# Expert routing, its VectorE work and the attention's weight splits moved into the first attention batch

**Profiler page.** How to read it: one execution, slowest core, us unless ns; L and a number is a source line. 1 busy time by engine, 2 the same in 40 slices (tenths; PEclk the granted TensorE clock), 3 DMA queues, 4 the chain that set the end, 5 groups by cost and what they waited for, 6 DMA issues and landing times.

```text
span 1791.0 us, 40571 instructions
## 1 busy us (share of the span) xinstructions
PE 1634.1 (91%) x10806; PEld 1384.4 (77%) x10806; DVE 1202.3 (67%) x3663; ACT 1075.9 (60%) x2791; POOL 827.8 (46%) x670
## 2 busy tenths in 40 slices
PE   5824799999999999999999999899999999999999
PEld 5823577777777777777777777689999999999987
DVE  7868586877767866767777678445555555555567
ACT  2322475775675756747756657466666666666652
POOL 0043342342432423424424334167777777777760
PEclk9966899999999999999999999999999999999999
DMA  7984443433434333434334343479999999998895
GB/s 285 369 302 83 108 129 97 117 118 113 145 107 123 119 106 104 127 97 139 105 116 139 101 123 108 138 151 182 189 183 196 194 174 198 210 174 162 138 249 188
DMA packets 192226, 277.91 MB, mean 155 GB/s; under 512 B 37304, under 2 KB 133695, under 8 KB 189444
## 3 DMA queue, kind: packets, MB, share of 16 engines
q0 software_dynamic: 60352, 92.59, 23.8%
q1 hardware_dynamic: 76708, 117.20, 23.2%
q10 hardware_dynamic: 54944, 65.52, 12.5%
HBM read 123.93 MB, written 131.76 MB: 143 GB/s over the span
## 4 chain that ended last, share of the span: by engine, by line
PE 60%; DVE 11%; issue 9%; ACT 6%; POOL 3%; DMA 3%; another core or an unknown queue 1%; DVEq 0%; ACTq 0%; POOLq 0%; SPq 0%
PE e_psH L1575 11%; PE e_psY L1586 11%; PE m_psT L1191 5%; PE m_psU L64 5%; PE m_psU L66 4%; DVE m_sc L1000 4%; PE m_psU L65 4%; PE m_psO L1211 4%; ACT m_sc L855 3%; PE m_psS L1174 3%; POOL sums L1540 3%; PE m_psY L64 3%; PE m_psY L66 3%; PE m_psY L65 3%; PE e_psX L1560 3%
## 5 line engine op out<-in xcount | busy, mean ns | idle before, releaser
L778 POOL DMA_INDIRECT slot_rows<-m_row,slots x256 | 270.2, 1056 | 588.1 <-ACT m_sc L855 530.1
L1540 POOL DMA_INDIRECT sums<-e_y,e_where x287 | 445.4, 1552 | 155.8 <-issue 97.2
L855 ACT ACTIVATE m_sc<-m_sc,m_low 128x512 f32<-128x512 f32 (+3 forms) x512 | 283.8, 557 | 173.9 <-DVE m_low L1000 141.4
L1000 DVE CUSTOM_DVE_ANT_0 m_sc<-m_psS,cst 128x512 f32<-128x512 f32 (+3 forms) x512 | 230.0, 486 | 126.8 <-PE m_psS L1174 116.3
L1575 PE MATMUL e_psH<-e_xt,e_w_of 128*128 128x128 f32 x2296 | 305.1, 276 | 3.2 <-ACT e_xt L1435 3.2
L1586 PE MATMUL e_psY<-e_w,e_ht 128*128 x1148 | 295.9, 380 | 1.7 <-ACT e_ht L1446 1.7
L1575 PEld LDWEIGHTS e_psH<-e_xt,e_w_of 128*128 128x128 f32 x2296 | 280.3, 192 | 3.8 <-ACT e_xt L1435 3.5
L1441 ACT ACTIVATE e_w_of<-e_w 128x512 f32 x287 | 181.0, 631 | 117.8 <-issue 117.0
L1191 PE MATMUL m_psT<-cst,m_sc 128*128 128x128 f32 x1280 | 202.1, 278 | 21.3 <-ACT m_pt L866 21.1
L1586 PEld LDWEIGHTS e_psY<-e_w,e_ht 128*128 128x128 f32 x1148 | 196.4, 191 | 17.5 <-issue 2.7
L1174 PE MATMUL m_psS<-m_ks,m_qs 96*128 96x256 f32 (+2 forms) x512 | 152.1, 366 | 47.4 <-DVE m_low L1000 38.6
(11 more groups left out here) (201 smaller groups left out, 3169.5 us busy)
## 6 DMA issues: line engine op xcount, KB each, us to landing
e_row<-slot_rows ACTq DMA_DIRECT2D x287, 144.5 KB
m_qs<-m_qhi SPq DMA_DIRECT2D x256, 64.0 KB, 2.0
e_w<-in_w SPq DMA_DIRECT2D x256, 64.0 KB
f_xt<-in_x SPq DMA_DIRECT2D x8, 1024.0 KB, 9.5
xnt_hi<-f_hi SPq DMA_DIRECT2D x8, 1024.0 KB, 4.6
xnt_lo<-f_lo SPq DMA_DIRECT2D x8, 1024.0 KB, 8.1
m_qs<-m_qlo SPq DMA_DIRECT2D x128, 64.0 KB, 2.0
sums<-empty POOLq DMA_DIRECT2D x32, 256.0 KB
```

The costliest lines, as they stand in the source:

```text
L778: pool.indirect_dma_start(out=xs, out_offset=bass.IndirectOffsetOnAxis(ap=slots_sb[:, g, k:k + 1], axis=0), in_=row[g % 2][:, :], in_offse ...
L855: nc.scalar.activation(cols, cols, ACT.Exp, bias=low[:, h % 2, i:i + 1], scale=-1.0, accum_out=total[:, h % 2, i:i + 1]).then_inc(exp_done, 1)
L1000: nc.vector.tensor_tensor_reduce(out=sc[:, h % 2, SPC[i]:SPC[i] + n], in0=psS[k % 2][:, 0:n], in1=mask[:, S - n:S], scale=1.0, scalar=3.0e ...
L1540: pool.indirect_dma_start(out=both_sums, out_offset=bass.IndirectOffsetOnAxis(ap=where[u % NY][:, 0:1], axis=0), in_=y[u % NY][:, :], in_o ...
```

**Old kernel.**

| what | value |
|---|---|
| time, median of 3 runs | 1800.45 us (1797.98 to 1802.45) |
| the profiled execution: its own time, and span | 1792.82 us, 1791.0 us |
| TensorE, VectorE, ScalarE, GpSimd busy | 91%, 67%, 60%, 46% of the span |
| 101 to 166 us: TensorE, VectorE, ScalarE busy; granted clock | 13.56, 58.84, 16.86 us; 0.55 |
| 304 to 446 us: TensorE, VectorE, ScalarE busy; granted clock | 135.10, 105.13, 90.93 us; 1.00 |
| first masking of head 0 in batch 0, in batch 1 | 165.11 us, 305.95 us |
| copy of the values ahead of batch 0, of batch 1, of batch 7 | 143.31, 305.75, 1036.14 us |
| last attention work | about 1156 us |

**Task.**

```python
def attention(xn):                    # 16 query heads of 32, one key/value head, rotary positions, causal
    q, (k, v) = xn @ w_q.T, split(xn @ w_kv.T)
    a = softmax(where(causal, -max, rotate(q) @ rotate(k).T))
    return (a @ v) @ w_proj.T + b_proj

def ffn(xn):                          # 4096 tokens, 32 experts in 4 groups of 8
    scores = sigmoid(xn @ gate_w.T)
    sb = scores + gate_bias
    group_scores = top_k(sb.reshape(T, 4, 8), 2)[0].sum(-1)       # the two best groups stay
    topi = top_k(masked to the two best groups, 8)                 # 8 experts a token
    wsel = scores[topi] / scores[topi].sum() * 2.5
    h = relu(x_lat @ w1[e].T) ** 2, with x_lat = xn @ fc1_w.T      # width 256, for each chosen expert
    routed = (sum over e of cw[e] * h @ w2[e].T) @ fc2_w.T
    shared = relu(xn @ up.T) ** 2 @ down.T
    return shared + routed
```

**Change tried.** Routing's VectorE work is cut into pieces. `sigmoid` and `add_groups` stay ahead of the batches; comparing groups, dropping groups, finding the eight largest, marking them (two pieces), picking, weighing, summing blocks, laying out, placing (two pieces), pads and tables each follow one head of batch 0, from head 0 to head 12. The running sums over token groups are made by matmuls that accumulate in the bank of the attention's output. The weights are loaded as 21 pieces of 512 columns into buffers of their own, five under way at a time, and ScalarE splits 4, then 4, then 2 before the first head, and 2 in each slot after that. GpSimd's scatters start with batch 1 and are spread over seven batches instead of eight. The load of wproj, the store of the weights and the store of the tables move into batch 0. `PROJ_AT` goes from 10 to 13. `column_blocks` lays wq and wup out by output column block.

```diff
-W = 1024
-R = 4
+SHIFT_BLOCK = 4
+NBLOCK = G // SHIFT_BLOCK
+PIECE = 512
+
+
+PIECES = [("wkv", 0), ("wq", 0), ("wup", 0), ("wq", 1), ("wup", 1), ("wdown", 0), ("wup", 2), ("wdown", 1), ("wup", 3), ("wdown", 2),
+          ("wup", 4), ("wdown", 3), ("wq", 2), ("wup", 5), ("wdown", 4), ("wup", 6), ("wdown", 5), ("wup", 7), ("wdown", 6),
+          ("wq", 3), ("wdown", 7)]
+PIECE_AT = {p: k + 1 for k, p in enumerate(PIECES)}
+SPLIT_FIRST, SPLIT_NEXT, SPLIT_BEFORE, SPLIT_A_SLOT = 4, 8, 10, 2
+UNDER_WAY = 5
+COUNT_SLOT, RANK_SLOTS = 8, (10, 11)
...
+    def load_piece(self, sp, piece):
+
+        u, before = PIECES.index(piece) % UNDER_WAY, PIECES.index(piece) // UNDER_WAY
+        if before:
+            sp.wait_ge(self.landed[u], 16 * before)
+        sp.dma_start(self.part(1, piece), self.part(0, piece)).then_inc(self.landed[u], 16)
...
     def load_inputs(self, sp, halves):
...
-        for k, (dram, hi, lo, n) in enumerate(self.pieces):
-            if k == self.made["wq"]:
-                for to, src in halves:
-                    sp.dma_start(to[:, :, :].bitcast(F32), src[0]).then_inc(self.x_in, 16)
-            if k >= R:
-                sp.wait_ge(self.lo_made, k - R + 1)
-            sp.dma_start(self.stage[k % R][:, 0:n], dram).then_inc(self.landed[k % R], 16)
...
+        for piece in PIECES[:2]:
+            self.load_piece(sp, piece)
+        for to, src in halves:
+            sp.dma_start(to[:, :, :].bitcast(F32), src[0]).then_inc(self.x_in, 16)
+        for piece in PIECES[2:]:
+            self.load_piece(sp, piece)
...
+    def count_tokens(self, pe):
+
+        pe.wait_ge(self.summed, 1)
         pe.wait_ge(self.rounded, 2)
-        for h in range(2):
-            half_g = slice(h * G // 2, (h + 1) * G // 2)
-            pe.matmul(self.totals[h], self.ones_r[:, :], self.picked_r[:, half_g, :], start=True, stop=True)
-            pe.matmul(self.ranks[h], self.tri_r[:, :], self.picked_r[:, half_g, :], start=True, stop=True).then_inc(self.counted, 1)
+        picked, within = self.blocks(self.picked_r), self.blocks(self.within_r)
+        out = self.bank[:, 0:NBLOCK * E].rearrange("p (b e) -> p b e", e=E)
+        pe.matmul(out, self.ones_r[:, :], within[:, :, 0, :], start=True, stop=False)
+        pe.matmul(out, self.ones_r[:, :], within[:, :, 3, :], start=False, stop=False)
+        pe.matmul(out, self.ones_r[:, :], picked[:, :, 3, :], start=False, stop=True).then_inc(self.counted, 1)
+
+    def rank(self, pe, h):
+
+        pe.wait_ge(self.rank_read, h)
+        half = slice(h * NBLOCK // 2, (h + 1) * NBLOCK // 2)
+        picked, within = self.blocks(self.picked_r)[:, half], self.blocks(self.within_r)[:, half]
+        out = self.bank.rearrange("p (b r e) -> p b r e", r=SHIFT_BLOCK, e=E)
+        pe.matmul(out, self.tri_r[:, :], picked, start=True, stop=False)
+        pe.matmul(out, self.ones_r[:, :], within[:, :, 0:1, :].broadcast_to([P, NBLOCK // 2, SHIFT_BLOCK, E]), start=False, stop=False)
+        pe.matmul(out[:, :, 1:4, :], self.ones_r[:, :], within[:, :, 1:4, :], start=False, stop=True).then_inc(self.ranked, 1)
...
+    def sum_blocks(self, dve):
+
+        nc, link = self.nc, lambda ins: self.link(dve, ins)
+        picked, within, into = self.blocks(self.picked), self.blocks(self.within), self.blocks(self.within_r)
+        nc.vector.tensor_scalar(into[:, 0, 0, :], picked[:, 0, 0, :], 0.0, None, ALU.mult)
+        link(nc.vector.tensor_copy(into[:, :, 1, :], picked[:, :, 0, :]))
+        for r in range(2, SHIFT_BLOCK):
+            link(nc.vector.tensor_tensor(into[:, :, r, :], within[:, :, r - 1, :], picked[:, :, r - 1, :], ALU.add))
+        link(nc.vector.tensor_tensor(self.block_sum, within[:, :, 3, :], picked[:, :, 3, :], ALU.add))
+        for b in range(1, NBLOCK):
+            link(nc.vector.tensor_tensor(into[:, b, 0, :], within[:, b - 1, 0, :], self.block_sum[:, b - 1, :], ALU.add))
+        dve.sem_inc(self.summed, 1)
+
+    def lay_out(self, dve):
+
+        nc, link = self.nc, lambda ins: self.link(dve, ins)
+        for z in self.tiles:
+            last = nc.vector.memset(z[:, 0:16], 0.0)
+        dve.wait_ge(self.counted, 1)
+        link(nc.vector.tensor_copy(self.count, self.bank[:, (NBLOCK - 1) * E:NBLOCK * E]))
+        dve.sem_inc(self.count_read, 1)
...
+    def place(self, dve, h):
+
+        nc, link = self.nc, lambda ins: self.link(dve, ins)
+        gs = slice(h * G // 2, (h + 1) * G // 2)
+        dve.wait_ge(self.ranked, h + 1)
+        if h == 0:
+            dve.wait_ge(self.tagged_saved, 16)
+        link(nc.vector.tensor_tensor(self.value, self.bank.rearrange("p (g e) -> p g e", e=E),
+                                     self.start1.unsqueeze(1).broadcast_to([P, G // 2, E]), ALU.add))
+        dve.sem_inc(self.rank_read, 1)
+        link(nc.vector.tensor_tensor(self.value, self.value, self.picked[:, gs, :], ALU.mult))
+        for g in range(G // 2):
+            last = nc.vector.max(self.top8[:, h * G // 2 + g, :], self.value[:, g, :])
         link(last)
-        link(nc.vector.scalar_tensor_tensor(out=other, in0=inc, scalar=1.0, in1=self.picked, op0=ALU.add, op1=ALU.mult))
-        for g in range(G):
-            last = nc.vector.max(self.top8[:, g, :], other[:, g, :])
-        link(last)
-        link(nc.vector.tensor_scalar(self.slots_sb[:, :, :], self.top8, -1.0, None, ALU.add))
+        link(nc.vector.tensor_scalar(self.slots_sb[:, gs, :], self.top8[:, gs, :], -1.0, None, ALU.add))
...
-PACE = B * NH * TB // (G // 2)
+PACE = (B - 1) * NH * TB // (G // 2)
...
+                if b == 0:
+                    routing.save_weights(sp)
+                    sp.dma_start(proj_raw[:, :, :].rearrange("p c n -> p (c n)"), wproj_dram).then_inc(proj_in, 16)
                 if not last:
                     sp.wait_ge(u_done, at(b, NU, U_AT["q3"] + 1))
                     load_tokens(b + 1, 0)
                 stack(b, 3, b)
+                if b == 0:
+                    routing.save_tables(sp)
                 if not last:
                     sp.wait_ge(u_done, at(b, NU, U_AT["up15"] + 1))
                     load_tokens(b + 1, 1)
                     stack(b + 1, 0, b)
+                if b == 0:
+                    sp.wait_ge(routing.tagged_saved, 16)
+                    sp.wait_ge(routing.expert_saved, 64)
+                    sp.sem_inc(tables_saved, 1)
 
...
-            pool.wait_ge(routing.slots_made, 1)
+            pool.wait_ge(routing.slots_made, 2)
             pool.wait_ge(routing.pads_made, 1)
             pool.wait_ge(routing.tagged_saved, 16)
+            pool.wait_ge(routing.expert_saved, 64)
...
-                pool.wait_ge(exp_done, at(g // 2, PACE, 2 * (g % 2 * TOPK + k)))
+                pool.wait_ge(exp_done, BASE + NH * TB + (g * TOPK + k) * PACE // (2 * TOPK))
...
-            n = routing.made["wup"]
             routing.exponentials(act)
-            routing.high_parts(act, 0, n)
+            routing.high_parts(act, 0, SPLIT_FIRST)
             for name in ("q0", "kv"):
                 copy_out(-1, name)
-            routing.copy_totals(act)
+            routing.high_parts(act, SPLIT_FIRST, SPLIT_NEXT)
             for name in ("q0", "kv"):
                 high(-1, name)
-            routing.high_parts(act, n, len(routing.pieces))
+            routing.high_parts(act, SPLIT_NEXT, SPLIT_BEFORE)
...
+                    if first and c == 1:
+                        act.wait_ge(routing.tagged_saved, 16)
...
-                    if s == 1 and first:
-                        act.wait_ge(routing.lo_made, len(routing.pieces))
...
+                    if first:
+                        k = SPLIT_BEFORE + SPLIT_A_SLOT * s
+                        routing.high_parts(act, k, k + SPLIT_A_SLOT)
...
-            routing.choose(dve)
+            routing.sigmoid(dve)
+            routing.add_groups(dve)
             for name in ("q0", "kv"):
                 rotate(-1, name)
             for name in ("q0", "kv"):
                 low_part(-1, name)
             place_values(-1)
-            routing.place(dve)
...
-                    if first and s == 0:
-                        routing.weigh(dve)
-                        routing.pads(dve)
-                    if first and s == 1:
-                        routing.tables(dve)
+                    if first:
+                        if s == 0:
+                            routing.compare_groups(dve)
+                        if s == 1:
+                            routing.drop_groups(dve)
+                        if s == 2:
+                            routing.find_largest(dve)
+                        if s in (3, 4):
+                            routing.mark_largest(dve, s - 3)
+                        if s == 5:
+                            routing.pick(dve)
+                        if s == 6:
+                            routing.weigh(dve)
+                        if s == 7:
+                            routing.sum_blocks(dve)
+                        if s == COUNT_SLOT:
```

(121 more changed lines are left out.)

108 lines of the change are left out of this document (34 added, 74 removed).

**Predicted.** It took VectorE's routing before the first masking to hold the kernel while TensorE mostly waits. A first head 30 us earlier less 9.5 us for a longer first batch gave 20.5 us less: 1780 us, range 1769 to 1791.

**Effect.** About level: a run takes 0.19% more time than it did.

| | before | after |
|---|---|---|
| median of 42 runs | 1796.45 us | 1799.92 us |
| ratio after / before | | 1.0019, 95% interval 1.0011 to 1.0027 |
| profiled execution: its own time, and span | 1792.82, 1791.0 us | 1802.25, 1800.0 us |

A forecast was written before the change was run, and what follows sets the result against it.

The forecast's parts named there:

- 9.5 us for a longer first batch: Batch 0: thirteen heads with a routing piece at 2.2 us each make 121.7 + 28.6 = 150.3 us, against 140.8 before.
- The first head starts about 30 us earlier: Before batch 0's first masking: values ready 10 us sooner and 21.5 us of placing moved away, less a split's possible wait.
- values that are ready near 133: Before the first head: query product copied at once, key/value work following, so values lie ready near 133 instead of 143.6: 10 us.
- the placing: VectorE's placing of tokens with experts, 143.63 to 165.11, no longer stands before the first head: 21.5 us.
- a split's wait: ScalarE before the first head: a weight split that waits for its piece to land may cost 1 to 2 us.
- VectorE is idle for a quarter of a later batch, so a piece of 3 us costs less than itself: Heads of batch 0: VectorE's idle time absorbs part of each routing piece, leaving 2.2 us a head, 28.6 us in all.
- The risk named: Batch 0: weight store, counting and 21 splits hold 13 heads to 13 us instead of 7; kernel 1829 us; slower 0.04.
- Scatters at zero: GpSimd's scatters, starting a batch later and closer together, fill its idle time in later batches: zero cost.

**Why the prediction was wrong.**

The prediction was 1780 us, 20.5 us faster: 30 us from an earlier first head, less 9.5 us for a longer first batch. Measured over 42 runs each, the kernel went from 1796.45 to 1799.92 us, 0.2% slower. The main cause is that the first attention batch hides almost nothing of the moved VectorE work: the pieces of routing are 30.5 us of VectorE's busy time there, and the batch is 33.4 us longer with them. With the whole routing chain put back ahead of the first head (splits and scatters as changed), batch 0 took 133.0 us instead of 166.4, and the kernel 1796.28 us, no slower than with the pieces.

Between the forecast (20.5 us less) and the profiled executions (9.0 us more) lie 29.5 us: 12.4 us in the start of the first head, 16.1 in the length of batch 0 (166.4 us against the forecast 150.3), 1.1 behind it. The 16.1 are 4.8 for the pieces (33.4 us against 28.6), 7.8 for weight splits and 4.6 for two slow heads, less 1.1, since a batch without routing took 120.6 us and not 121.7.

**"The first head starts about 30 us earlier": right mechanism, 12 us lost to order.** The sum was 10 us from values that are ready near 133, and 21.5 us from the placing, less a split's wait. The values were copied at 137.41, and the first masking moved from 165.11 to 147.46 us, 17.6 us. The term left out that the stacked queries are loaded by the same queue behind all 21 weight pieces (issued at 140.32, scores at 146.44), and that ScalarE makes the high part of the queries behind a split whose piece had not landed (133.73). With only these two orders turned round, the first masking was at 135.57, 29.5 us earlier than before the change, and the kernel took 1791.59 us. That this meets the 30 us so closely is partly luck: the sum had nothing for the time from the values to the first scores, in which VectorE stood for 3.76 us even then, and the values came at 131.52, earlier than forecast.

**"VectorE is idle for a quarter of a later batch, so a piece of 3 us costs less than itself": this step failed.** It took VectorE's idle time as an average, and charged 13 heads with a piece 2.2 us each, 28.6 us above a batch without routing, for all that batch 0 would hold. Batch 0 took 166.4 us, 45.8 above batch 1's 120.6. The pieces alone cost 33.4 us; that 28.6 is not far from it is luck, since the pieces were 2.3 us of work on average and not 3, and almost none of it was hidden. VectorE's idle 31 us of a batch lie for the most part where a piece behind the scaling can't use them: about 0.84 us in most heads between masking and scaling, where it waits for exponentials, and 8.4 us in the last 24.8 us of the batch. A piece can use only the wait for the next head's scores, which among heads 0 to 12 comes behind heads 0, 4 and 8 (2.33, 2.79 and 2.89 us) and hardly elsewhere. In the kernel before, with 32 useless MAX8 (3.07 us) added in batches without routing, three such pieces behind heads 0, 4 and 8 cost 1.4 us together, three behind heads 2, 6 and 10 cost 12.1 us, and thirteen behind heads 0 to 12 cost 34.3 us of their 39.9.

**What the 45.8 us are.** 33.4 us are the chain, with VectorE's waits of about 4 us for counted and ranked tokens in it: batch 0 without it took 133.0. 7.8 us are the weight splits behind heads 0 to 5: with all of them ahead of the first head as well, batch 0 took 125.2. The sum had nothing for them in the batch; it named them only as a way to a slower kernel. The remaining 4.6 us stand mostly in two heads of that kernel: head 0, 2.7 us longer than in later batches at a granted clock of 0.54, and head 10, 2.8 us longer; that head 10 waits for the store of the weights is read from a trace and was not tried apart.

**The risk named was the right place.** The strongest way to a slower kernel was that counts, store and splits hold the heads to 13 us each. Heads 0 to 12 took 7.6 to 12.1 us, 9.7 on average (126.5 us from the first masking of head 0 to that of head 13), and what held them was the pieces themselves and, for less, the splits. VectorE's waits for counted and ranked tokens were 2.8 and 1.3 us, small beside them.

**Scatters at zero: not contradicted.** Batches 1 to 6 took 727.0 us after and 730.4 before, and the rest of the span was 4.4 us longer after; each is from one execution, and the denser scatters were not tried alone. In the three other kernels with the scatters as changed batches 1 to 6 took 726.4 to 729.0 us. A stall in head 4 (12.2 to 13.5 us instead of 8 to 9) is in 5 of 15 later batches of the traces with the old scatters that had no work added, and in none of 24 with the new ones; that points to a small gain that the zero leaves out.

**The balance.** In the profiled executions 17.6 us earlier and 25.6 us longer, hence 8.0 us later at batch 1. The 25.6 us would be more if the kernel before had not had a stall in heads 3 and 4 of batch 0: they took 26.3 us before, with VectorE busy for 8.35, and 15.7 after, and what removed the stall was not tried. Between the medians the change costs 3.5 us; the difference is within what single executions scatter by. Had the two orders of the queries been right, the change would have been 0.23% faster (ratio 0.9977), and with chain and splits both ahead of the first head 0.33% (0.9967), neither near the forecast 20.5 us.

**What to carry to other kernels.**

Before work is laid behind another stage on an engine that is not the busiest, look at where that engine's idle time lies and what ends it: only idle time that comes directly behind the place of the new work takes it up, and an average share says nothing of it. A slot whose period already equals the engine's own chain (masking, wait for exponentials, scaling) lengthens by the whole piece, and the busiest engine then idles and loses clock on top. When loads are cut into small pieces on one queue, check what stands behind the last piece: here the small load that starts the next stage was issued behind 21 pieces; put ahead of 11 of them, together with one change of order on ScalarE, it let the stage begin 11.9 us earlier.

**What the runs showed of the hardware.**

- A VectorE product of two 128x256 operands in SBUF took 1.11 to 1.48 us beside a GpSimd subtraction of 128x512 (1.28 us), and 0.42 us without one. The Trainium skill ("SBUF — State Buffer", section "SBUF: two separate sides") says that a VectorE operation with two SBUF inputs and a GpSimd operation that reads SBUF exclude each other by a lock held for a whole instruction. The rows agree: in the changed kernel GpSimd's 1.28 us began at 158.47, and the product issued at 158.75 ended at 160.03, 0.28 us behind it:

```profile
158.47 1.28 POOL L400 TENSOR_TENSOR wup_lo<-wup_raw,wup_hi 128x512 fp32r<-128x512 f32 x1 [19.96 <-ACT wup_hi L415]
...
158.75 1.28 DVE L1063 TENSOR_TENSOR m_sq<-m_relu 128x256 f32<-128x256 f32 x1
```

  Where the product started first, by 0.03 us (207.63 against 207.66, in the kernel with the chain whole), it took its 0.42 us, and the subtraction 1.53. So small GpSimd pieces spread over a stage that VectorE paces are not free: with eleven weight splits (ScalarE's part and GpSimd's together) heads 1 to 6 took 46.9 us instead of 37.9, and VectorE's busy time in them grew by 8.9 us for the same instructions.
- TensorE's granted clock fell in the wake of an idle stretch of a few microseconds: with a piece of 3.07 us on VectorE TensorE idled for 3.71 us, and the clock went from 1.00 in that head to 0.72 in the next; over a batch with thirteen pieces it was 0.93, a mixture of 1.2 and 2.4 GHz, and the same 754 matmuls kept TensorE busy for 126.4 us instead of 114.9.
